# A mixture-of-experts stage whose scatter-adds wait only where the expert list changes

## The diff under test

The chip makes a table `add_after` with one number for each block: the count of the other `sub`'s landings for which the block's add waits. Where the block's number is not the preceding one's plus one (a new list, or an empty block), it is the count of the preceding block, as before; elsewhere it is 32 less, the count of the block two earlier than that. It is at least 32. GpSimd loads two numbers into registers at the head of each step and waits on these.

```diff
+        add_after = after_sort(NE, parts=1, dt=I32)
+        apart, add_count = (after_sort(NE // 2, 2, parts=1) for _ in range(2))
...
+            pool.wait_ge(s_lists, 1)
+
             def add_step(i):
+                after = None if is_first(i) else [pool.value_load(add_after[0:1, bass.ds(2 * i + s, 1)], min_val=32, max_val=32 * (NE // 2)) for s in range(2)]
                 for sub in range(2):
                     held(pool, "pool", s_ex_dve[sub], done(EX_DVE, "gated", i))
-                    if sub:
-                        held(pool, "pool", s_exst[0], 32 * (i + 1))
-                    elif not is_first(i):
-                        held(pool, "pool", s_exst[1], 32 * i)
+
+                    if after is not None:
+                        held(pool, "pool", s_exst[1 - sub], after[sub])
+                    elif sub:
+                        held(pool, "pool", s_exst[0], 32)
...
             v.sem_inc(s_etab, 1)
+
+
+            link(v.tensor_scalar(tile_sum[:, :], tile_sum[:, :], float(ZERO_AT // EROWS), None, ALU.min))
+            apart_flat = apart.rearrange("p m s -> p (m s)")
+            link(v.memset(apart_flat[:, 0:1], 1.0))
+            link(v.tensor_tensor(apart_flat[:, 1:NE], tile_sum[:, 1:NE], tile_sum[:, 0:NE - 1], ALU.subtract))
+            for sub in range(2):
+                link(v.tensor_scalar(add_count[:, :, sub], ramp[0:1, 0:NE // 2], float(sub), None, ALU.add))
+            link(v.tensor_scalar(apart_flat, apart_flat, 1.0, -1.0, ALU.not_equal, ALU.add))
+            link(v.tensor_tensor(add_count[:, :, :], add_count[:, :, :], apart, ALU.add))
+            link(v.tensor_scalar(add_count[:, :, :], add_count[:, :, :], 32.0, 32.0, ALU.mult, ALU.max))
+            link(v.tensor_copy(add_after, add_count.rearrange("p m s -> p (m s)")))
+            v.sem_inc(s_lists, 1)
```

More of the change, by code:

```diff
@@ L402, in gnn_moe @@
         s_b1, s_b1T, s_b1c, s_b2 = sem("s_b1"), sem("s_b1T"), sem("s_b1c"), sem("s_b2")
-        s_etab = sem("s_etab")
+        s_etab, s_lists = sem("s_etab"), sem("s_lists")
         s_disp = sem2("s_disp")
```

## The computation

```python
x = x + _L0_gnn_ref(_layernorm(x), src, dst, edge_weight, weight, b)   # 200,000 edges
xn = layernorm(x) * gamma + beta
top_vals, top_idx = top_k(xn @ Wr + br, 2)
w = softmax(top_vals)
for e in range(8):
    h = gelu(xn @ W1[e] + b1[e])              # 256 -> 512
    y = y + (h @ W2[e] + b2[e]) * w_full[..., e, None]
x = x + y
```

## Baseline

| | |
|---|---|
| median of 3 | 4369.56 us (4368.2 to 4370.42) |
| profiled execution | 4365.73 us, span 4363.9 us |
| TensorE busy | 3089.9 us (71%) |
| VectorE busy | 2840.9 us (65%) |
| GpSimd busy | 2864.5 us (66%) |
| GpSimd, the adds to `sums` (line 676) | 212 issues, 333.0 us busy, 396.7 us idle before them |
| the chain that ended last | adds to `sums` in flight: 10% of the span |

### Profiler output for the unedited kernel

How to read it: one execution, slowest core, us unless ns; L and a number is a source line. 1 busy time by engine, 2 the same in 40 slices (tenths; PEclk the granted TensorE clock), 3 DMA queues, 4 the chain that set the end, 5 groups by cost and what they waited for, 6 DMA issues and landing times. The chain is left out here.

```text
span 4363.9 us, 63437 instructions
## 1 busy us (share of the span) xinstructions
PE 3089.9 (71%) x15672; PEld 1944.4 (45%) x15673; DVE 2840.9 (65%) x6728; ACT 851.9 (20%) x1745; POOL 2864.5 (66%) x2606
## 2 busy tenths in 40 slices
PE   6676677775767767767777777777764438888884
PEld 3444455442333333333333333333324437777773
DVE  8899899993555555555555555555548756566663
ACT  0244344430000000000000000000006634333331
POOL 0177778787777777777777777777736774444442
PEclk9788888886666676666667676766555559999997
DMA  0123111112333333333333333333595334444446
GB/s 26 55 90 100 56 37 37 33 28 61 105 103 106 105 104 105 105 103 105 105 106 106 106 107 107 107 106 107 95 109 194 125 114 75 77 78 78 78 81 155
DMA packets 222959, 401.31 MB, mean 92 GB/s; under 512 B 54167, under 2 KB 155340, under 8 KB 220356
## 3 DMA queue, kind: packets, MB, share of 16 engines
q0 software_dynamic: 137216, 282.92, 27.1%
q1 hardware_dynamic: 78020, 100.02, 7.4%
q10 hardware_dynamic: 7552, 16.78, 1.1%
HBM read 303.88 MB, written 108.73 MB: 95 GB/s over the span
## 5 line engine op out<-in xcount | busy, mean ns | idle before, releaser
L850 PE MATMUL psum<-rows,lohot 128*128 128x256 f32 x3456 | 1601.6, 584 | 607.3 <-DVE lohot L1483 353.1
L641 POOL DMA_INDIRECT rows<-h_rows,fold x1728 | 1657.6, 959 | 551.6 <-issue 468.7
L850 PEld LDWEIGHTS psum<-rows,lohot 128*128 128x128 f32 x3456 | 781.8, 269 | 1405.7 <-DVE lohot L1483 704.7
L1492 DVE TENSOR_TENSOR acc<-acc,psum 128x256 f32 x1728 | 728.2, 421 | 819.8 <-PE psum L850 805.5
L617 POOL DMA_INDIRECT runs_out<-rec_out,addr x448 | 639.3, 1427 | 380.0 <-issue 372.7
L1483 DVE TENSOR_SCALAR lohot<-ramp,fold 128x128 f32<-128x128 f32 x1728 | 617.4, 362 | 169.6 <-issue 162.1
L676 POOL DMA_INDIRECT sums<-rows,node_st x212 | 333.0, 1571 | 396.7 <-DMA sums<-rows,node_st 325.1
L1100 ACT CAST fold<-psum 128x32 int32<-128x32 f32 x54 | 10.1, 186 | 2095.7 <-PE psum L833 2021.9
L894 PE MATMUL psum<-acc,late 128*128 x2544 | 304.2, 282 | 82.7 <-DVE late L1728 82.5
L750 PE MATMUL psum<-lovals,rows 128*128 128x192 bf16 x3136 | 288.5, 247 | 33.5 <-DVE lovals L1412 33.4
L656 POOL DMA_INDIRECT expert_in<-rows,slot_st x196 | 227.2, 1159 | 126.3 <-DVE rows L1616 63.4
(11 more groups left out here) (239 smaller groups left out, 2788.0 us busy)
## 6 DMA issues: line engine op xcount, KB each, us to landing
rows<-h_rows,fold POOLq DMA_INDIRECT x1728, 2.8
late<-expert_in SPq DMA_DIRECT2D x106, 260.0 KB, 3.2
sums<-acc SPq DMA_DIRECT2D x7, 1792.0 KB, 15.8
out_dram<-sums SPq DMA_DIRECT2D x4, 3125.0 KB, 26.2
acc<-in_x_dram SPq DMA_DIRECT2D x13, 896.0 KB
h_rows<-late SPq DMA_DIRECT2D x42, 256.0 KB
acc<-in_L_ffn_W_dram ACTq DMA_DIRECT2D x16, 512.0 KB, 8.7
weight_pairs<-acc ACTq DMA_DIRECT2D x8, 1024.0 KB, 5.2
```

The lines of the kernel that those rows point to most:

```text
L641: pool.indirect_dma_start(out=rows[:, slot_k, :], out_offset=None, in_=h_rows[:, :], in_offset=bass.IndirectOffsetOnAxis(ap=rec_idx[:, b, ...
L850: mm(bank[k % 4][:, 0:D], pick[:, k % 4, :], rows[:, k % PER, :], start=True, stop=True).then_inc(s_sum, 1)
L1492: v.tensor_tensor(at, at, bank[k % 4][:, 0:D], ALU.add).then_inc(s_acc, 1)
```

## Timing with the edit

The edit saved 2.3% of the run time.

The changed kernel took 4269.32 us (4268.47 to 4271.35, four runs) against 4368.88 us before (4367.06 to 4370.42, four runs): a ratio of 0.9773, 95% interval 0.9756 to 0.979, or 99.6 us less. The profiled execution has a span of 4269.3 us.

What follows compares the result with a forecast made beforehand. The prediction took TensorE, at some 12.1 us a step, to bound the changed expert stage: 1.4 us less on about 49 free steps, some 68 us, likeliest 4302 us, 8 in 10 between 4284 and 4336.

Steps and rivals of the forecast that it cites:

- The loop of adds as the limit before: Expert stage, kernel before: a loop through GpSimd (two 1.55 us issues, landing 3.9 us after an issue) sets the 13.5 us step.
- TensorE as the limit after: Expert stage, changed kernel: GpSimd needs about 7.5 us a step, so TensorE becomes the limit, at some 12.1 us.
- some 12.1 us: Expert stage: expected time of a step without the landing wait, set by TensorE, 1.4 us less than before.
- 49 free steps: Expert stage: about 49 of 53 steps lose the landing wait, each 1.4 us shorter, some 68 us in all.
- List ends and empty blocks: Expert stage: the wait stays at some eight list ends and for the empty blocks behind the last list.
- Register loads and table: Two GpSimd loads a step have over 3 us of room; the dozen small VectorE table operations cost nothing.

## Afterwards

### Why the prediction had the mechanism right and the gain too small

**Main cause.** Before, a step of two blocks was a loop of two landings: add, landing, next add, landing. VectorE could not write the next result before its buffer's add had landed, works in order, and so gave TensorE the split activations late. With the wait left only at list ends, TensorE runs without a gap between them and sets the step: 13.48 us a step before, 11.52 after (first add of the first step to first add of the 52nd: 687.7 and 587.5 us over 51 steps), and 51 x 1.96 = 100 us, which is the measured 99.6 us. With the same code and a table that demands the wait at every block, the kernel took 4368.84 us, the time of before (ratio 1.0005, 0.9995 to 1.0014): the gain is the waits, and nothing else that can be measured.

**The loop of adds as the limit before: right.** With a third of the down products left out the kernel before took 4364.25 us in one run, within its own spread.

**TensorE as the limit after: right.** It is busy for 157.00 of 157.00 us where no list ends, and with the same products left out the changed kernel fell by 52 us to 4217.55 in one run. Not all of the 93 us taken out of TensorE showed: with them gone a step takes 9.98 us and not 9.6, so something else, which no run singles out, takes over about 1.4 us below TensorE's 11.37.

**The step that failed: "some 12.1 us" for a free step.** It is 11.37; on the 49 free steps of the forecast that is 36 us more of gain, and the forecast came out 33 us too high. The forecast took TensorE's busy time per step of the waiting kernel, 335.5 us over 28.1 steps or 12.0 us, for its floor. That busy time held two things that vanish when the waits do. One is the modelled tails of matmuls, which count as busy when a pause follows and overlap the next group otherwise (1.06 us for the transposes, which take 0.89 when the next group follows at once). The other is a lower clock after pauses. TensorE's timeline in the kernel before (start us, us, what, idle before it):

```profile
3912.54 5.43 PE L894 MATMUL psum<-acc,late 128*128 x48
...
3926.05 7.10 PE L894 MATMUL psum<-acc,late 128*128 x48 [1.94 <-DVE late L1728]
...
3939.71 5.44 PE L894 MATMUL psum<-acc,late 128*128 x48 [0.42 <-DVE late L1728]
...
3953.01 5.43 PE L894 MATMUL psum<-acc,late 128*128 x48 [1.74 <-DVE late L1728]
```

and its windows, one step with no lower clock in it and the stretch from the second of these products to the next up product:

```profile
3912.54:3926.05 13.51, 11.57 (x115) 10.27 (x113) 8.18 (x25) 7.28 (x13) 6.30 (x4) 1.00 0.46 80
3926.05:3932.99 6.94, 6.94 (x48) 5.54 (x49) 3.41 (x10) 0.03 (x1) 3.17 (x2) 0.75 0.54 116
```

The same 48 matmuls took 7.10 us at a mean granted clock of 0.75, so part of them at the lower level, 1.2 GHz; ten of the 53 down products went like that. It cost nothing there: the next pause was 0.42 us in place of about 1.7, and after none of the first nine was it over 0.8, as the loop of adds set the step. But it stood in the busy time as if it were work: TensorE was busy some 16 us more from 3800 to 4180 us than its 28.1 steps of work take, and the seven slow products there make 11.4 of them (7.10 in place of 5.43 us, mostly). The tails make most of the rest: the step at full clock was busy 11.57 us, 0.20 over 11.37.

The rows had the right figure: just after the stage began, TensorE was busy 26.71 us for 266 matmuls at full clock. That is 26.71/2.375 = 11.2 us a step; the forecast divided the 28 us of the stretch, pauses included, and got 11.8. The Trainium skill, "TensorE: Matmul & The Clock Gate", section "Wait — 56ns, not 53.3ns?", spaces warm matmuls by N / 2.4 GHz and 2.5 ns, an estimate of 96 x 109.2 + 16 x 55.8 ns = 11.38 us a step; the trace agrees (11.37). The Trainium skill, "Perfetto Trace Analysis", section "Identifying the Most-Contended Engine", says that matmul busy share is not a good measure of how close TensorE is to its roofline, because pipelined instructions look smaller in the trace. The trace agrees that it misleads, but in the other direction: 335.5 us busy for work of 28.1 x 11.37 = 319 us.

**List ends and empty blocks: about right.** The forecast left four of 53 steps without gain. TensorE paused for VectorE at five places, 1.18, 1.71, 1.11, 1.59 and 0.89 us by the trace; with 51 x 11.37 = 579.9 us that explains all but about 1 us of the 587.5. The last two steps still wait for each landing: from the first add of the 52nd step to the end of the span it was 66.3 us before and is 66.8 after.

**Register loads and table: right that they cost nothing that shows.** The kernel with the wait at every block carries them all and took the time of before, 4368.84 against 4368.13 us; its GpSimd had some 3 us of waiting for each landing, as the forecast had said.

**Of the two waits in a step, one made the difference.** This the forecast did not separate. With only the wait of block 0 for the step before put back, the kernel took 4267.21 us, no different from the change; with only the wait of block 1 for block 0 of its own step put back, 4303.89 us. By its trace the second closes a loop through VectorE's one result buffer for block 1, 23.7 us for the two steps read, against TensorE's 22.7; that this loop makes the loss is argued, as no run opened it by a second buffer. The first left TensorE without a pause but at list ends, so no loop that it closes is longer than TensorE's work. Both together made 13.5 us a step.

### What to carry to other kernels

TensorE's busy time in a stretch that waits can lie above its floor (here 335.5 us for 319 us of work): take the start-to-start distance of groups that follow at once, or the busy time per matmul of a stretch at full clock, and only then subtract. When a wait is taken out of a loop, follow every loop that it closes, also the one through the buffer that the waiting transfer holds and the engine that works in order behind it; of two equal-looking waits one may cost nothing, as here (4267.21 us with one of them put back, 4303.89 with the other).

### What was not expected of the hardware

The landing of an add took 3.8 us in the median with adds of two blocks in flight and 3.9 us with one, and the issues kept 1.55 us. After pauses of much the same length (1.94 and 1.74 us above) TensorE's next 48 matmuls took 7.10 us in one case and 5.43 in the other; what tells the two apart was not followed.
